# Channel attention on eight cores: the addition of queries and maximum moves from VectorE into TensorE's accumulation, with a ScalarE copy behind it

## The chip, the cores and the metric

The kernel runs on the 8 cores of one Trainium2 chip. The metric is the device time of one execution in microseconds, that of the slowest core. Times are given as the median of several executions with the lowest and the highest. The profile shows one execution on the slowest of its cores. Engines are TensorE (PE, its weight loads PEld), VectorE (DVE), ScalarE (ACT), GpSimd (POOL) and SyncE (SP), which issues DMAs.

## The reference

The model is four layers, each a cross attention and a feed-forward part, on `x` of 16 x 128 x 256 with a context of the same shape. The third layer's attention is the one that matters here. Each batch entry's 128 rows are split into 16 heads of 8 rows; the 256 channels attend to each other, so that a head's scores are 256 x 256 with a contraction over only 8 rows:

```python
def _L2_xattn_ref(qkv, y):
    bs, width, length = qkv.shape
    ch = width // N_HEADS
    q = qkv.reshape(bs * N_HEADS, ch, length)
    k = v = y.reshape(bs * N_HEADS, ch, -1)
    scale = 1.0 / math.sqrt(math.sqrt(ch))
    weight = jnp.einsum('bct,bcs->bts', q * scale, k * scale)
    weight = jax.nn.softmax(weight.astype(jnp.float32), axis=-1)
    a = jnp.einsum('bts,bcs->bct', weight, v)
    return a.reshape(bs, -1, length)
...
x = x + jnp.tanh(g_xattn[2]) * _L2_xattn_ref(_layernorm(x, axis=-1), ctx_2048)
```

## The kernel before

Each core has 256 of the 2048 rows, as `NT` = 2 tiles of 128 rows by 256 channels. The program is a sequence of phases, each written as a block with one instruction list per engine; semaphores order the engines among each other, and within an engine the written order holds. The phase in question is `channel_attention_phase`, from line 1407; the trace has it from about 146 to 192 us. A gated feed-forward phase follows, whose weights GpSimd splits during this phase (L1484, L1486).

A core has 32 heads of this attention, worked on in `NU` = 8 rounds u of `NBLK` = 4 heads. A head m takes 32 partitions of the array and of the tiles (`head(m)`). In these 32 rows stand three parts of 8 rows of queries (`qs`) and keys (`kst`), and one row (`MAXROW` = 24) that is one in the keys and carries minus the maximum of the scores in the queries: so the second product of queries and keys gives the scores less their maximum, ready for the exponential.

A round has these steps:

- `scores_for_max(u, m)`, TensorE, L1606: the scores of head m, two matmuls (32 rows of the array, 256 columns), into one of three banks `ps_m`.
- `maximum(u, m)`, VectorE, L1503: minus the maximum over a bank of 512, into a column of `neg_max`.
- `rows_of_max(u)`, TensorE, L1615: two full matmuls of 256 columns, `neg_max` against the two halves of `spread` (an identity in one half, zeros in the other), turn these columns into rows in the first half of the bank `ps_q`.
- `queries_with_max(u)`, VectorE, L1511: `ps_q` plus the queries `qs`, into one of two buffers `qs_max`.
- `scores(u, heads)`, TensorE, L1627: the scores less their maximum, two matmuls a head, into one of three banks `ps_s`. They wait for `qm_ready`, that is for `queries_with_max`.
- `exponentials(u)`, ScalarE, L1572: four of 128 x 512, from `ps_s` to `prob`.
- `values(u)`, TensorE, L1639: 16 matmuls, four heads side by side, into a half of `ps_o`, two rounds later.
- `evacuate(u)`, ScalarE, L1565: that half to `osb`; `transposed(u)`, TensorE, L1648: two transposes into the second half of `ps_q`; `normalise(u)`, VectorE, L1518 and L1519: reciprocal of the sums and the product, into `at`.
- At the end of each tile `result`, L1655, and `added` on VectorE.

The loops over k set the order by hand and interleave five rounds: at step k, TensorE does `transposed(k-4)`, `rows_of_max(k-1)`, filler matmuls (`keep_busy`, L163: 24 of them for k below 3, 4 up to k = 8), `values(k-3)`, `scores_for_max(k, 3)`, then `scores(k-1, 0, 1)`, `scores_for_max(k+1, 0)`, `scores(k-1, 2)`, `scores_for_max(k+1, 1)`, `scores(k-1, 3)`, `scores_for_max(k+1, 2)`. VectorE does `maximum(k, 0)`, `maximum(k, 1)`, `queries_with_max(k-1)`, `maximum(k, 2)`, `normalise(k-4)`, `maximum(k, 3)`. ScalarE does `evacuate(k-3)` and `exponentials(k-1)`. Ahead of the rounds, and once more in step 1, `all_queries` (L1595, L1596) makes the queries, eight full matmuls of 256 columns for a tile, and ScalarE copies them to `qs` (L1560).

The scores of head 3 wait for the exponential of head 0 of the same round, since both use the same one of the three banks `ps_s`:

```python
            for m in heads:
                pe.wait_ge(s_taken, entry(u, m) - 2)
```

Of the kernel before, what the change touches and what calls it, by code (L numbers as in the profile page):

```python
# [16 lines left out]
P = 128  # L17
CH = C // P
# [12 lines left out]
ALU = mybir.AluOpType  # L31
# [19 lines left out]
def wait(eng, sem, value):  # L51

    if value > 0:
        eng.wait_ge(sem, value)


def within(b, count=NT):
    return 0 <= b < count
# [85 lines left out]
def add_tile(nc, dve, g, r, ys, factor, x_done, stats_done):  # L144

    nc.vector.scalar_tensor_tensor(g.x[:, r], ys, factor, g.x[:, r], ALU.mult, ALU.add).then_inc(x_done, 1)
    dve.wait_ge(x_done, r + 1)
    nc.vector.bn_stats(g.stats[:, r], g.x[:, r]).then_inc(stats_done, 1)
# [1251 lines left out]
NBLK = P // BLK  # L1400
NGRP = P // (NBLK * HT)
MAXROW = 3 * HT
VC = HT + 1
NU = NT * NGRP


def channel_attention_phase(nc, ctx, a, g):
# [8 lines left out]
    spread = ph.sb("spread", [P, 2, C], F32R)  # L1416
# [3 lines left out]
    qs = ph.sb("qs", [P, NT, NGRP, C], F32R)  # L1420
    qs_max = ph.sb("qs_max", [P, 2, C], F32R)
# [8 lines left out]
    ps_q = ph.ps("q", [P, 2, C])  # L1430
# [7 lines left out]
    rows_made = ph.sem("rows_made")  # L1438
    qm_ready = ph.sem("qm_ready")
    s_made = ph.sem("s_made")  # L1440
    s_taken = ph.sem("s_taken")
# [9 lines left out]
    def entry(u, m):  # L1451


        return 2 + m if u == 0 else 2 * NT + NBLK * u + m

    def query_entry(r, half):
        return half if r == 0 else 2 + NBLK + half

    def queries_needed(u):
        r, grp = divmod(u, NGRP)  # L1460
        return query_entry(r, grp // 2) + 1
# [7 lines left out]
    with nc.Block(no_gpsimd_drain=True) as block:  # L1469
        @block.sync  # L1470
        def _(sp):
            sp.dma_start(g.swi_raw[:], a["swi_w"].rearrange("n p w -> p n w")).then_inc(g.swi_loaded, 16)
            sp.dma_start(g.unit[:], a["swi_unit"]).then_inc(g.swi_loaded, 16)
            sp.dma_start(g.down[:], a["swi_down"]).then_inc(g.swi_loaded, 16)
            for (name, _), tile in zip(CAUSAL_CONSTS, g.causal):
                sp.dma_start(tile[:], a[name]).then_inc(g.causal_loaded, 16)
# [12 lines left out]
        @block.vector  # L1489
        def _(dve):  # L1490
            norm.on_vector(nc, dve)
            step = Steps(dve, q_steps)
            for r in range(NT):
                step(norm.apply(nc, q[:, r], g.x, r))
                step(nc.vector.tensor_copy(qh[:, r], q[:, r]))
                nc.vector.tensor_tensor(ql[:, r], q[:, r], qh[:, r], ALU.subtract).then_inc(q_ready, 1)
            dve.wait_ge(blanks_ready, 1)
            after = Steps(dve, at_steps)

            def maximum(u, m):  # L1500
                dve.wait_ge(smax_made, NBLK * u + m + 1)
                wait(dve, rows_made, u - 1)
                nc.vector.tensor_reduce(neg_max[:, u % 2, :, m, MAXROW:MAXROW + 1], ps_m[(NBLK * u + m) % 3][:], AX.X,  # L1503
                                        ALU.max, negate=True).then_inc(max_ready, 1)

            def queries_with_max(u):

                r, grp = divmod(u, NGRP)
                dve.wait_ge(rows_made, u + 1)
                wait(dve, s_made, entry(u - 2, NBLK - 1) + 1 if u > 1 else 0)  # L1510
                nc.vector.tensor_tensor(qs_max[:, u % 2], ps_q[:, 0], qs[:, r, grp], ALU.add).then_inc(qm_ready, 1)  # L1511

            def normalise(u):

                r, grp = divmod(u, NGRP)
                dve.wait_ge(ot_made, u + 1)
                ot = ps_q[:, 1].rearrange("p (h m e) -> p h m e", h=2, m=NBLK)
                after(nc.vector.reciprocal(rec[:], ot[:, :, :, HT]))  # L1518
                nc.vector.tensor_tensor(at[:, r, :, grp], ot[:, :, :, 0:HT],  # L1519
                                        rec[:].rearrange("p h (m o) -> p h m o", o=1)  # L1520
                                        .to_broadcast([P, 2, NBLK, HT]), ALU.mult).then_inc(at_ready, 1)

            def added(r):
                dve.wait_ge(xt_made, r + 1)
                add_tile(nc, dve, g, r, ps_m[r][:, 0], g.gates[:, 2:3], x_done, stats_done)

            for k in range(NU + 4):
                if k < NU:
                    maximum(k, 0)
                    maximum(k, 1)  # L1530
                if within(k - 1, NU):
                    queries_with_max(k - 1)
                if k < NU:
                    maximum(k, 2)
                if within(k - 4, NU):
                    normalise(k - 4)
                if k < NU:
                    maximum(k, 3)
                if k == NU + 1:
                    added(0)  # L1540
            added(NT - 1)
            dve.wait_ge(stats_done, NT)

        @block.scalar
        def _(act):

            nc.scalar.activation(table[:], g.gates[:, 0:1], ACT.Exp)
            for h in range(2):
                for n in range(2):
                    nc.scalar.activation(spread[:, h, n * P:(n + 1) * P], g.ident[:], ACT.Identity,  # L1550
                                         scale=1.0 if n == h else 0.0).then_inc(spread_ready, 1)
            blank = g.ident[:].rearrange("p (o c) -> p o c", o=1).to_broadcast([P, 2 * 2, P])
            nc.scalar.activation(neg_max[:].rearrange("p u n m e -> p (u n) (m e)"), blank, ACT.Identity,
                                 scale=0.0).then_inc(blanks_ready, 1)

            def queries_taken(r):
                for half in range(2):
                    e = query_entry(r, half)
                    act.wait_ge(s_made, e + 1)
                    nc.scalar.copy(qs[:, r, 2 * half:2 * half + 2], ps_s[e % 3][:]).then_inc(s_taken, 1)  # L1560

            def evacuate(u):
                act.wait_ge(av_made, u + 1)
                wait(act, ot_made, u - 1)
                nc.scalar.copy(osb[:, u % 2], ps_o[:, u % 2]).then_inc(o_ready, 1)  # L1565

            def exponentials(u):
                wait(act, av_made, u - 2)
                for m in range(NBLK):
                    e = entry(u, m)  # L1570
                    act.wait_ge(s_made, e + 1)
                    nc.scalar.activation(prob[:, u % 3, m], ps_s[e % 3][:], ACT.Exp).then_inc(s_taken, 1)  # L1572

            queries_taken(0)
            for k in range(1, NU + 3):
                if within(k - 3, NU):
                    evacuate(k - 3)
                if k - 1 < NU:
                    exponentials(k - 1)
                if k == 1:  # L1580
                    queries_taken(1)

        @block.tensor
        def _(pe):
# [24 lines left out]

            def rows_of_max(u):  # L1610

                wait(pe, qm_ready, u)
                pe.wait_ge(max_ready, NBLK * (u + 1))
                for n in range(CH):
                    ins = nc.tensor.matmul(ps_q[:, 0], neg_max[:, u % 2, n].rearrange("p m e -> p (m e)"), spread[:, n],  # L1615
                                           start=(n == 0), stop=(n == CH - 1))
                ins.then_inc(rows_made, 1)

            def scores(u, *heads):
# [46 lines left out]
            for k in range(NU + 4):  # L1666
                if within(k - 4, NU):
                    transposed(k - 4)
                if within(k - 1, NU):
                    if k == 1:  # L1670
                        pe.wait_ge(spread_ready, 4)
                    rows_of_max(k - 1)
# [805 lines left out]
```

## Time and profile before

| | us |
|---|---|
| median of 3 runs | 272.52 |
| lowest, highest | 271.88, 272.90 |
| the profiled execution's own time | 272.02 |
| its span on the slowest core, core 0 | 270.2 |
| spans of its other cores | 264.7 to 269.1 |
| busy in the span: TensorE, VectorE, ScalarE, GpSimd | 219.8, 169.5, 132.7, 112.6 |

The span goes from the first to the last instruction of a core; the execution's own time is a little more, since it has what lies around the span. Busy time is no measure of what binds: an engine can be busy in a stage beside one that holds everything up. Rows of the trace give an instruction's start in us from the span's start, its duration, its engine and line, what it writes and reads (`out<-in`), and in brackets the idle time of the engine just before it with the operation that ended it. Matmuls are pipelined, so that their durations overlap; the distance between starts is what one takes of the engine. A row with x4 is four instructions in a row, and its duration reaches from the start of the first to the end of the last.

### The profile page before, as it was taken

To read this page: it belongs to the slowest core of one execution; us is meant where nothing else is said; L and a number is where in the kernel's file an instruction comes from. 1 tells how busy PE (TensorE), PEld (TensorE's weight loads), DVE (VectorE), ACT (ScalarE), POOL (GpSimd) and SP (SyncE) were. 2 spreads that over 40 slices of the span, in tenths; PEclk is the share of its full clock that TensorE was granted. 3 is DMA by queue.
4 is the path that set the end of the run, shared out by engine and by line. 5 is a ranking of instruction groups with operands and counts; after the bars stand their busy time and mean duration, and the time that the engine had idled before them with its cause. 6 is when DMAs were issued, how large, how long until landed. Compare 5 with 4: busy or idle time off the path is not lost. (4 is left out here: it accounts for less than half of the span.)

```text
span 270.2 us, 6601 instructions; the slowest of 8 cores (264.7 to 270.2 us)
## 1 busy us (share of the span) xinstructions
PE 219.8 (81%) x2654; PEld 189.9 (70%) x2655; DVE 169.5 (63%) x392; ACT 132.7 (49%) x276; POOL 112.6 (42%) x116
## 2 busy tenths in 40 slices
PE   0177988939989989999998988878798598998962
PEld 0153777835979979999988865545697487887651
DVE  1879888513654477546456668862478555576794
ACT  1666741750634376566424066663166437752711
POOL 1577330891330089888801099200100069004550
PEclk9999999995999999999999999999999999999999
DMA  7999999986030006540003800000000050000001
GB/s 147 286 331 348 329 314 347 325 226 226 2 119 1 2 13 220 184 168 2 0 2 75 321 1 2 2 0 2 0 2 0 0 178 2 4 2 2 0 2 39
DMA packets 9293, 28.57 MB, mean 106 GB/s; under 512 B 1390, under 2 KB 2542, under 8 KB 8240
## 3 DMA queue, kind: packets, MB, share of 16 engines
q1 hardware_dynamic: 9024, 27.33, 31.8%
q0 software_dynamic: 240, 0.83, 1.1%
q8 instruction: 21, 0.34, 0.5%
q14 instruction: 8, 0.07, 0.1%
HBM read 27.90 MB, written 0.26 MB: 104 GB/s over the span
## 5 line engine op out<-in xcount | busy, mean ns | idle before, releaser
L1256 POOL TENSOR_TENSOR experts_low<-ahead_moe_raw,experts_high 128x768 fp32r<-128x768 f32 x18 | 34.9, 1951 | 21.3 <-ACT experts_high L1218 21.3
L163 PE MATMUL wkv_ps_free<-all_ones_bf 128*128 128x128 bf16 x304 | 20.3, 229 | 12.6 <-DVE wkv_shift L467 12.6
L163 PEld LDWEIGHTS wkv_ps_free<-all_ones_bf 128*128 128x128 bf16 x304 | 18.9, 104 | 15.0 <-issue 15.0
L1503 DVE TENSOR_REDUCE ca_neg_max<-ca_ps_m 128x2 fp32r<-128x512 f32 x32 | 20.5, 685 | 5.3 <-PE ca_ps_m L1606 5.3
L1572 ACT ACTIVATE ca_prob<-ca_ps_s 128x512 f32<-128x512 f32 x32 | 16.5, 602 | 9.0 <-PE ca_ps_s L1627 8.3
L1297 DVE TENSOR_TENSOR moe_hid_l<-moe_hid,moe_hid_h 128x512 fp32r<-128x512 f32 x13 | 13.8, 1065 | 8.9 <-ACT moe_hid_h L1241 8.9
L1263 DVE TENSOR_TENSOR moe_silu<-moe_silu,moe_ps_u 128x512 f32<-128x512 f32 x13 | 8.9, 688 | 11.1 <-ACT moe_silu L1224 11.1
L861 POOL TENSOR_TENSOR experts_low<-ahead_moe_raw,experts_high 128x768 fp32r<-128x768 f32 x8 | 15.2, 1931 | 1.2 <-DVE ret_yn L819 1.0
L1359 PE MATMUL moe_ps_y<-experts_high,moe_hid_h 128*128 128x256 f32 x52 | 14.8, 285 | 0.6 <-DVE moe_hid_l L1297 0.6
L1338 PE MATMUL moe_ps_g<-experts_xh,experts_high 128*128 128x256 f32 x52 | 14.2, 294 | 1.3 <-POOL experts_low L1256 1.3
L1218 ACT CAST experts_high<-ahead_moe_raw 128x768 fp32r<-128x768 f32 x18 | 14.9, 829 | 0.4 <-PE moe_ps_y L1359 0.4
L1241 ACT CAST moe_hid_h<-moe_hid 128x512 fp32r<-128x512 f32 x13 | 8.1, 620 | 13.6 <-DVE moe_hid L1284 13.6
L1359 PE MATMUL moe_ps_y<-experts_low,moe_hid_h 128*128 128x256 f32 x52 | 14.7, 283 | 0.0
L1359 PE MATMUL moe_ps_y<-experts_high,moe_hid_l 128*128 128x256 f32 x52 | 14.7, 283 | 0.0
L1873 ACT ACTIVATE causal_prob<-causal_ps_s,causal_neg 128x128 f32<-128x128 f32 x32 | 11.3, 369 | 6.5 <-DVE causal_neg L1805 6.4
L1338 PE MATMUL moe_ps_g<-experts_xh,experts_low 128*128 128x256 f32 x52 | 13.6, 283 | 0.0
L1338 PE MATMUL moe_ps_u<-experts_xh,experts_high 128*128 128x256 f32 x52 | 13.6, 283 | 0.0
L1338 PE MATMUL moe_ps_u<-experts_xh,experts_low 128*128 128x256 f32 x52 | 13.6, 283 | 0.0
L1224 ACT ACTIVATE moe_silu<-moe_ps_g 128x512 f32<-128x512 f32 x13 | 7.8, 596 | 10.3 <-PE moe_ps_u L1338 10.3
L163 PEld LDWEIGHTS ret_ps_bank<-all_ones_bf 128*128 128x128 bf16 x168 | 10.9, 104 | 2.0 <-issue 1.7
L1627 PE MATMUL ca_ps_s<-ca_qs_max,all_kst 32*128 32x256 f32 x64 | 7.9, 324 | 5.4 <-ACT ca_prob L1572 5.4
L163 PE MATMUL ret_ps_bank<-all_ones_bf 128*128 128x128 bf16 x168 | 11.7, 228 | 0.0
(371 smaller groups left out, 671.7 us busy)
## 6 DMA issues: line engine op xcount, KB each, us to landing
ahead_moe_raw<-in_moe_w SPq DMA_DIRECT2D x13, 768.0 KB, 5.4
swi_w_swi_raw<-in_swi_w SPq DMA_DIRECT2D x1, 2304.0 KB, 9.9
wkv_xs<-in_x_all SPq DMA_DIRECT2D x4, 512.0 KB, 7.9
all_v<-in_ctx SPq DMA_DIRECT2D x2, 1024.0 KB, 14.4
all_vt<-in_ctx_t SPq DMA_DIRECT2D x1, 2048.0 KB, 28.3
all_bit_wq<-in_ca_k SPq DMA_DIRECT2D x1, 1024.0 KB, 18.3
ahead_ret_pack<-in_ret_pack SPq DMA_DIRECT2D x1, 1024.0 KB, 21.4
all_bit_raw<-in_bit_gate_w SPq DMA_DIRECT2D x1, 1024.0 KB, 29.1
```

The costliest lines, as they stand in the source:

```text
L163: nc.tensor.matmul(bank[:, 0:P], g.ones_bf[:], g.ones_bf[:], start=True, stop=True)
L861: nc.gpsimd.tensor_tensor(g.low[:, t % RING], g.moe_raw[:, t % RAW], g.high[:, t % RING], ALU.subtract).then_inc(w_low, 1)
L1218: nc.scalar.copy(g.high[:, t % ring], g.moe_raw[:, t % RAW]).then_inc(high_ready, 1)
L1241: nc.scalar.copy(hid_h[:, p % 2], hid[:, p % 2]).then_inc(hid_h_ready, 1)
L1256: nc.gpsimd.tensor_tensor(g.low[:, t % ring], g.moe_raw[:, t % RAW], g.high[:, t % ring], ALU.subtract).then_inc(low_ready, 1)
L1263: nc.vector.tensor_tensor(silu[:, p % 2], silu[:, p % 2], ps_u[p % 2][:], ALU.mult).then_inc(prod_ready, 1)
L1297: nc.vector.tensor_tensor(hid_l[:, p % 2], hid[:, p % 2], hid_h[:, p % 2], ALU.subtract).then_inc(hid_l_ready, 1)
L1338: ins = nc.tensor.matmul(dst[:, cols], wt[:, t % ring, at], xt[:, h], start=(m == 0), stop=(m == 3 * CH - 1))
L1359: ins = nc.tensor.matmul(ps_y[:, r], ht[:, p % 2, at], wt[:, t % ring, 2 * C:3 * C], start=(t == 0 and m == 0 and r == 0), stop=(t == tile ...
L1503: nc.vector.tensor_reduce(neg_max[:, u % 2, :, m, MAXROW:MAXROW + 1], ps_m[(NBLK * u + m) % 3][:], AX.X, ALU.max, negate=True).then_inc(ma ...
L1572: nc.scalar.activation(prob[:, u % 3, m], ps_s[e % 3][:], ACT.Exp).then_inc(s_taken, 1)
L1873: nc.scalar.activation(prob[:, n % 2, i], ps_s[n % 2][:, i], ACT.Exp, bias=neg[:, u:u + 1], accum_out=total[:, u:u + 1]).then_inc(prob_rea ...
```

## The change

`queries_with_max` leaves VectorE. Its addition is done by TensorE: `rows_of_max` first multiplies an identity (the first 128 columns of `spread`) with the queries into `ps_q`, and the two matmuls of the rows of maximum accumulate on it. ScalarE then copies the sum to `qs_max`, ahead of `evacuate` in its list of each step. `normalise` gets a further wait, for the copy of four rounds later (in the same step k), since both read the bank `ps_q`. The new matmul stands ahead of the wait for the maxima and behind the wait for the copy of the round before.

```diff
@@ VectorE
-            def queries_with_max(u):
-
-                r, grp = divmod(u, NGRP)
-                dve.wait_ge(rows_made, u + 1)
-                wait(dve, s_made, entry(u - 2, NBLK - 1) + 1 if u > 1 else 0)
-                nc.vector.tensor_tensor(qs_max[:, u % 2], ps_q[:, 0], qs[:, r, grp], ALU.add).then_inc(qm_ready, 1)
-
             def normalise(u):
 
                 r, grp = divmod(u, NGRP)
                 dve.wait_ge(ot_made, u + 1)
+                dve.wait_ge(qm_ready, min(u + 4, NU))
                 ot = ps_q[:, 1].rearrange("p (h m e) -> p h m e", h=2, m=NBLK)
...
                 if k < NU:
                     maximum(k, 0)
                     maximum(k, 1)
-                if within(k - 1, NU):
-                    queries_with_max(k - 1)
-                if k < NU:
                     maximum(k, 2)
@@ ScalarE
+            def queries_with_max(u):
+                act.wait_ge(rows_made, u + 1)
+                wait(act, s_made, entry(u - 2, NBLK - 1) + 1 if u > 1 else 0)
+                nc.scalar.copy(qs_max[:, u % 2], ps_q[:, 0]).then_inc(qm_ready, 1)
+
...
             for k in range(1, NU + 3):
+                if k - 1 < NU:
+                    queries_with_max(k - 1)
                 if within(k - 3, NU):
                     evacuate(k - 3)
@@ TensorE
             def rows_of_max(u):
 
+                r, grp = divmod(u, NGRP)
                 wait(pe, qm_ready, u)
+                pe.wait_ge(s_taken, queries_needed(u))
+                nc.tensor.matmul(ps_q[:, 0], spread[:, 0, 0:P], qs[:, r, grp], start=True, stop=False)
                 pe.wait_ge(max_ready, NBLK * (u + 1))
                 for n in range(CH):
                     ins = nc.tensor.matmul(ps_q[:, 0], neg_max[:, u % 2, n].rearrange("p m e -> p (m e)"), spread[:, n],
-                                           start=(n == 0), stop=(n == CH - 1))
+                                           start=False, stop=(n == CH - 1))
                 ins.then_inc(rows_made, 1)
```

## Rows read from the trace of the kernel before

**Rows 1.** The page, its first line: the slowest core's span.
```profile
span 270.2 us, 6601 instructions; the slowest of 8 cores (264.7 to 270.2 us)
```

**Rows 2.** Busy time in the stretch 160 to 182 us, core 0: (x) counts instructions.
```profile
core 0: us, PE busy (x) PEld busy (x) DVE busy (x) ACT busy (x) POOL busy (x), PEclk, DMA share, GB/s
160.00:182.00 22.00, 18.01 (x233) 11.52 (x232) 17.34 (x37) 14.26 (x29) 10.57 (x9) 1.00 0.01 2
```

**Rows 3.** Who waited for whom, 149 to 192 us: total us, times, longest.
```profile
PE ca_ps_s L1627 <- ACT ca_prob L1572: 5.4, 8, 0.9
DVE ca_neg_max L1503 <- PE ca_ps_m L1606: 5.3, 8, 2.2
DVE ca_qs_max L1511 <- PE ca_ps_q L1615: 3.6, 6, 1.5
...
PE ca_ps_q L1648 <- ACT ca_osb L1565: 1.0, 2, 0.5
...
PE ca_ps_m L1655 <- DVE ca_at L1519: 0.6, 1, 0.6
```

**Rows 4.** Groups by line, 149 to 194 us: busy us, mean ns, idle before.
```profile
L1503 DVE TENSOR_REDUCE ca_neg_max<-ca_ps_m 128x2 fp32r<-128x512 f32 x32 | 20.5, 685 | 5.3 <-PE ca_ps_m L1606 5.3
L1511 DVE TENSOR_TENSOR ca_qs_max<-ca_ps_q,ca_qs 128x256 fp32r<-128x256 f32 x8 | 3.4, 424 | 3.6 <-PE ca_ps_q L1615 3.6
...
L1565 ACT COPY ca_osb<-ca_ps_o 128x256 f32<-128x256 f32 x8 | 3.0, 373 | 10.9 <-PE ca_ps_o L1639 10.9
L1560 ACT CAST ca_qs<-ca_ps_s 128x512 fp32r<-128x512 f32 x3 | 1.7, 590 | 0.0
...
L1615 PE MATMUL ca_ps_q<-ca_spread,ca_neg_max 128*128 128x256 f32 x16 | 3.9, 326 | 0.0
```

**Rows 5.** Timeline of one round: start us, duration us, engine, line, operation, idle before.
```profile
171.65 2.07 ACT L1572 ACTIVATE ca_prob<-ca_ps_s 128x512 f32<-128x512 f32 x4
...
172.39 0.35 PE L1627 MATMUL ca_ps_s<-ca_qs_max,all_kst 32*128 32x256 f32 x1 [0.65 <-ACT ca_prob L1572]
...
173.11 0.48 PE L1615 MATMUL ca_ps_q<-ca_spread,ca_neg_max 128*128 128x256 f32 x2
...
173.43 0.40 PE L163 MATMUL ca_ps_o<-all_ones_bf 128*128 128x128 bf16 x4
173.63 0.42 DVE L1511 TENSOR_TENSOR ca_qs_max<-ca_ps_q,ca_qs 128x256 fp32r<-128x256 f32 x1 [0.20 <-PE ca_ps_q L1615]
...
173.76 1.05 PE L1639 MATMUL ca_ps_o<-ca_prob,all_va 128*9 128x256 f32 x16
173.97 0.68 DVE L1503 TENSOR_REDUCE ca_neg_max<-ca_ps_m 128x2 fp32r<-128x512 f32 x1
174.57 0.20 DVE L1518 RECIPROCAL ca_rec<-ca_ps_q 128x8 f32<-128x8 f32 x1
...
174.75 0.40 PE L1627 MATMUL ca_ps_s<-ca_qs_max,all_kst 32*128 32x256 f32 x3
...
174.88 0.37 ACT L1565 COPY ca_osb<-ca_ps_o 128x256 f32<-128x256 f32 x1 [1.16 <-PE ca_ps_o L1639]
...
175.28 1.29 DVE L1503 TENSOR_REDUCE ca_neg_max<-ca_ps_m 128x2 fp32r<-128x512 f32 x2 [0.26 <-PE ca_ps_m L1606]
175.39 1.09 ACT L1572 ACTIVATE ca_prob<-ca_ps_s 128x512 f32<-128x512 f32 x2
```

**Rows 6.** Timeline, three matmuls of the query projection, each 128x256 fp32r.
```profile
147.87 0.28 PE L1595 MATMUL ca_ps_s<-ca_qh,all_ca_sel 128*128 128x256 f32 x1
...
147.99 0.28 PE L1596 MATMUL ca_ps_s<-ca_ql,all_ca_sel 128*128 128x256 f32 x1
...
148.11 0.28 PE L1595 MATMUL ca_ps_s<-ca_qh,all_ca_sel 128*128 128x256 f32 x1
```

**Rows 7.** Timeline of an early round with the long filler.
```profile
158.50 1.51 PE L163 MATMUL ca_ps_o<-all_ones_bf 128*128 128x128 bf16 x24
...
159.95 0.40 PE L1627 MATMUL ca_ps_s<-ca_qs_max,all_kst 32*128 32x256 f32 x3
```

## The prediction

> **What bounds the kernel now.** I began with the page's first line and with the profiled execution: 272.02 us, of which the slowest core's span is 270.2 us [rows 1]; the other 1.8 us lie around the span. The edit touches one phase, channel attention, so the shares of the whole span decide nothing here. I took the busy time of its steady stretch, 160 to 182 us: in 22.00 us TensorE is busy for 18.01, VectorE for 17.34, ScalarE for 14.26, at a granted clock of 1.00, that is at the 2.4 GHz level [rows 2]. TensorE and VectorE are too close to be told apart by shares, so the next view is who waited for whom. The reader is to see that the two relations are not alike. VectorE waits for TensorE twice over: 5.3 us before its maxima and 3.6 us before the additions of queries and maximum (L1511), the very operation that is removed. TensorE waits for VectorE once, for 0.6 us, at the end of the phase before the last transposes. What TensorE does wait for in every round is ScalarE's first exponential: 5.4 us in 8 waits [rows 3].
>
> Then one round in order of time [rows 5]. From the first exponential at 171.65 to the next at 175.39 is 3.74 us. It goes: the exponential of head 0 (ScalarE, 0.60), and at 172.39 TensorE resumes with the scores of head 3 after 0.65 us idle. From there TensorE has no idle time in the rows: scores, scores for the next maxima, two transposes, the two matmuls of the rows of maximum at 173.11, four fillers at 173.43, sixteen matmuls for the values at 173.76, scores of the next round at 174.75, and with them ready ScalarE starts the next exponential at 175.39. So a round is TensorE's own queue, about 3.0 us, plus one trip to ScalarE and back of about 0.74. VectorE's addition stands beside it: it runs from 173.63 to 174.05, and TensorE first wants its result at 174.75. That is 0.70 us of slack. In the early rounds the slack is as large by another route: 24 fillers from 158.50 hold TensorE until its scores at 159.95 [rows 7].
>
> **Removed from VectorE: 8 additions, 8 x 0.424 = 3.4 us busy [rows 4].** The next VectorE instruction starts 0.34 us after the addition (173.63 to 173.97), so a round gets back 0.34 us. What does VectorE do with it? The maximum of block 2 starts at once, but the maximum of block 3 behind it (175.28, after 0.26 us of idle time) needs scores that TensorE starts only after the values. It is fed by TensorE and cannot start earlier. VectorE works about 3.28 us of a 3.74 us round; after the change about 2.94 with about 0.80 idle. Value on the path: 0.
>
> **Added to TensorE: 8 matmuls with their weight loads.** Each is full array, 256 columns, fp32r, the first of three in its accumulation, and it stands in front of the two of rows_of_max. Its inputs are old: the queries have been there since before the first round, and the bank is free when the earlier round's copy is done, which the two present matmuls already await. TensorE is not waiting at that place in any steady round, so nothing hides it. The price is the start-to-start distance in a stream of its own kind. The query projection, with the same shape and type, starts at 147.87, 147.99, 148.11: 0.12 us each [rows 6]. The mean duration of the present L1615 matmuls, 0.326 us [rows 4], is a latency in which the next one already runs; the pair takes 0.48 together, and the fillers start 0.32 after the pair's start [rows 5]. So 8 x 0.12 = 0.96 us is added. Bounds: below, 0, if the maxima of a round were late and the new matmul ran in their wait; above, the whole 0.326 for each, 2.6 us. I take 0.12, the row of the same kind and shape in a stream, since the new matmul has neighbours of its own form behind it and full-array transposes ahead. The new semaphore wait in front of it (queries copied) was met long ago and costs nothing that I can see in rows; if it does, the upper bound has it.
>
> Beside that row a rule can be laid. The Trainium skill ("TensorE: Matmul & The Clock Gate", Back-to-back issue gap) gives 262 cycles for 256 columns at the warm clock, an estimate of 0.109 us each or 0.87 us for eight; its Single matmul latency gives (398 + 256) / 2.4 = 0.27 us for one that nothing follows, an estimate of 2.2 us. The rule that speaks against the change is the second, and it has a rival of its own below.
>
> **Moved to ScalarE: 8 copies of 128x256 out of the bank.** The nearest row is the copy of the outputs, same shape and source, 0.373 us; the widest bound is the cast of 128x512 to fp32r, 0.590; below, nothing makes it shorter than the 0.34 distance of VectorE's own. I take 0.373 [rows 4]. 8 x 0.373 = 3.0 us on an engine busy 14.26 of 22.00 us. Where does it fall? In the round shown ScalarE's four exponentials end at 171.65 + 2.07 = 173.72. The sum of the bank is ready at 173.11 + 0.48 + 0.12 = 173.71. The two meet, so the copy starts near 173.75 and ends near 174.13, by the bound 174.34. TensorE wants it at 174.75 + 0.12 = 174.87. The slack shrinks from 0.70 to 0.74, 0.53 at the bound: it stays on the order of half a microsecond, and the cost on the path is 0. The copy of the outputs behind it (174.88 after 1.16 us idle) waits for the values anyway and moves only with TensorE [rows 5]. If the cover were gone, each round would pay up to the copy's own 0.37.
>
> **Added wait on VectorE.** Normalise now waits for ScalarE's copy of the newer round. Today it starts at 174.57 behind the maximum of block 2 [rows 5]. With the addition gone it could start 0.34 us earlier, at 174.23; the copy ends near 174.13, so the wait is met or nearly. Queued behind normalise on VectorE is the maximum of block 3, which cannot start before 175.28 + 0.12 anyway; for it to be late the copy would have to end after about 174.9. Who waits for that maximum is TensorE's scores of the next round and the rows of maximum. Cost 0. No DMA is added, moved or passed, and SyncE's and GpSimd's queues are untouched.
>
> **Sum.** 0 (VectorE) + 0.96 (TensorE) + 0 (ScalarE) + 0 (wait) = +0.96 us. Nothing behind the phase absorbs it: at the end TensorE and VectorE run in a chain of short waits (1.0 us for the copied outputs, 0.6 for the normalised ones [rows 3]), and the next phase starts from its result. Against the profiled execution 272.02 + 0.96 = 272.98; that execution is 0.5 below the median shown, so against the median 272.52 + 0.96 = 273.48, forecast **273.5 us**. A difference of 0.5%, 1.4 us, is about what a measurement of this kernel can tell from no change: below 271.2 or above 273.9. The forecast is inside it, on the slow side.
>
> **Rivals.**
> - **The matmul's whole duration (slower).** The new matmul is paid as one that stands alone, because a semaphore wait follows it ahead of the other two. Price 8 x 0.326 = 2.6 us: 275.1. For it: 0.326 is what the L1615 rows show. Against it: waits already stand between the transposes and the pair, and TensorE shows no idle time there. This is the case of the skill's Single matmul latency named above. Chance 0.13.
> - **ScalarE becomes the wait (slower).** One mechanism: the copy sits in ScalarE's queue behind the previous round's four exponentials, and scores of the next round wait for it. It decides from the point where the copy ends after 174.87 in the round shown, that is if it started 0.74 us later than I place it. Price: the copy itself, 8 x (0.12 + 0.37) = 3.9 us: 276.4. Against it: ScalarE is idle 1.16 us right behind the place [rows 5]. Chance 0.06.
> - **VectorE was the bound after all (faster).** 8 x 0.34 = 2.7 us come back and the matmul lies in the wait for the maxima: 269.8. For it: VectorE's 17.34 of 22.00 us. Against it: TensorE's wait list has no VectorE in the rounds, and VectorE idles before L1511 and L1503. Chance 0.05.
> - **It makes no difference.** The matmul runs in a wait for a maximum, or a filler's place gives it back: 272.5. For it: the first and the last round have short waits. Against it: six steady rounds without one. Chance 0.06.
>
> **How the numbers follow.** The forecast's case has 0.70. It spreads by what the runs shown do, 0.6 below and 0.4 above their median: 272.9 to 273.9, with 0.07 of its 0.70 above 273.9. Slower by over 0.5%: 0.07 + 0.13 + 0.06 = 0.26. Within: 0.63 + 0.06 = 0.69. Faster: 0.05. The range takes in the case without effect with the spread of the runs below it, 271.9, and the upper bound of the matmul's price, 275.1; outside stand the third and the second rival, 0.11 together, and the tails.
>
> **What would show it.** Right: L1615's neighbourhood has three matmuls, the pair's fillers start 0.44 after the group's start instead of 0.32, a round lasts 3.86 instead of 3.74, TensorE's wait for the first exponential stays near 5.4 us in total, the phase is about 1 us longer, VectorE's idle time grows by some 3 us, and ScalarE's new copy ends before TensorE's scores. Wrong: rounds at 3.74 or less (the bound was elsewhere), rounds near 4.0 with idle time between the new matmul and the pair (its whole duration is paid), or idle time of TensorE ahead of L1627 put down to the new copy (ScalarE is the wait). A round below 3.74 would make my reading of the waits wrong, not only a size.

## The result, and the profile after

The changed kernel takes 274.15 us, the median of 14 runs (273.15 to 275.81), against 272.49 us for the kernel before in the same measurement: a ratio of 1.0068, 95% interval 1.0045 to 1.0092. In a second measurement on another occasion it was 274.05 against 272.73, ratio 1.0049 (1.0026 to 1.0072). The change makes the kernel slower, by half a per cent or somewhat more. The forecast was 273.5. Some executions fall into a slower state, in which the cores of one die run at a lower granted clock than the others; every ratio leaves them out, and so do the times in the table of experiments, where the kernel before stands at 272.44.

The profiled execution took 273.29 us. Its first line:

```profile
span 271.4 us, 6626 instructions; the slowest of 8 cores (266.7 to 271.4 us)
```

The stretch of steady rounds, on the slowest core, which is core 6 here; it answers to [rows 2]:

```profile
core 6: us, PE busy (x) PEld busy (x) DVE busy (x) ACT busy (x) POOL busy (x), PEclk, DMA share, GB/s
160.00:182.00 22.00, 18.03 (x234) 11.87 (x234) 15.00 (x30) 16.30 (x35) 11.24 (x9) 1.00 0.01 2
```

VectorE's work fell from 17.34 to 15.00 us and ScalarE's rose from 14.26 to 16.30. TensorE, at 18.03, looks as it did. Only the order of time shows what became of it. The waits of the phase, which answer to [rows 3]:

```profile
DVE ca_neg_max L1503 <- PE ca_ps_m L1604: 10.0, 9, 2.2
...
PE ca_ps_s L1628 <- ACT ca_prob L1568: 5.4, 8, 0.9
...
DVE ca_rec L1512 <- ACT ca_qs_max L1556: 2.5, 4, 1.9
```

TensorE's wait for the first exponential is 5.4 us in 8 waits, as before. VectorE's wait ahead of its maxima has grown from 5.3 to 10.0 us, and a new wait of 2.5 us for the copy stands ahead of its reciprocals; the wait of 3.6 us ahead of the additions is gone with them. So 5.3 + 3.6 = 8.9 us of waiting became 10.0 + 2.5 = 12.5: what VectorE was relieved of, 3.4 us, became idle time. One round in order of time, to be held against [rows 5]:

```profile
167.82 2.06 ACT L1568 ACTIVATE ca_prob<-ca_ps_s 128x512 f32<-128x512 f32 x4
...
168.56 0.35 PE L1628 MATMUL ca_ps_s<-ca_qs_max,all_kst 32*128 32x256 f32 x1 [0.64 <-ACT ca_prob L1568]
...
169.08 0.44 PE L1649 MATMUL ca_ps_q<-all_ident,ca_osb 128*128 128x128 f32 x2
...
169.28 0.36 PE L1613 MATMUL ca_ps_q<-ca_qs,ca_spread 128*128 128x256 f32 x1
...
169.48 0.39 PE L1616 MATMUL ca_ps_q<-ca_spread,ca_neg_max 128*128 128x256 f32 x2
...
169.72 0.40 PE L163 MATMUL ca_ps_o<-all_ones_bf 128*128 128x128 bf16 x4
...
169.91 0.37 ACT L1556 CAST ca_qs_max<-ca_ps_q 128x256 fp32r<-128x256 f32 x1
...
170.04 1.05 PE L1640 MATMUL ca_ps_o<-ca_prob,all_va 128*9 128x256 f32 x16
170.38 0.21 DVE L1512 RECIPROCAL ca_rec<-ca_ps_q 128x8 f32<-128x8 f32 x1 [0.18 <-ACT ca_qs_max L1556]
...
171.03 0.40 PE L1628 MATMUL ca_ps_s<-ca_qs_max,all_kst 32*128 32x256 f32 x3
...
171.16 0.37 ACT L1561 COPY ca_osb<-ca_ps_o 128x256 f32<-128x256 f32 x1 [0.88 <-PE ca_ps_o L1640]
...
171.56 2.48 DVE L1503 TENSOR_REDUCE ca_neg_max<-ca_ps_m 128x2 fp32r<-128x512 f32 x4 [0.71 <-PE ca_ps_m L1604]
171.67 2.07 ACT L1568 ACTIVATE ca_prob<-ca_ps_s 128x512 f32<-128x512 f32 x4
```

From exponential to exponential is now 171.67 - 167.82 = 3.85 us, where it was 3.74. TensorE resumes with the scores of head 3 at 168.56, 0.74 behind the exponential's start, as before. Then the group of the bank has three matmuls: L1613 at 169.28, L1616 at 169.48, and the fillers start at 169.72, 0.44 after the group's start against 0.32 before. That is the added 0.12. ScalarE's copy runs from 169.91 to 170.28, right behind the four exponentials, and TensorE asks for its result at 171.03: 0.75 us of slack. Normalise follows the copy at 170.38, and VectorE then has 0.71 us of idle time ahead of its next maximum. The groups of the new and the changed operations:

```profile
L1616 PE MATMUL ca_ps_q<-ca_spread,ca_neg_max 128*128 128x256 f32 x16 | 3.2, 280 | 0.0
L1613 PE MATMUL ca_ps_q<-ca_qs,ca_spread 128*128 128x256 f32 x8 | 3.0, 372 | 0.0
...
L1556 ACT CAST ca_qs_max<-ca_ps_q 128x256 fp32r<-128x256 f32 x8 | 3.0, 376 | 5.0 <-PE ca_ps_q L1616 4.9
```

The new matmul's own duration is 0.372 us, but the next one starts before it has ended. The first of the group stands 0.20 us ahead of the second here, and the whole group of three takes 0.12 more than the group of two did: a third of the duration. The mean duration of the two old matmuls fell from 0.326 to 0.280 us, since the longer one, the first of its group, is now the new one.

### The profile page after: what moved, and what is told of

The parts are those of the page before. It is cut to its first block and busy times, and to the rows that moved or that the text cites. A ratio compares the mean times of both kernels' runs of the same rounds, so it can differ in the third digit from the quotient of the medians.

```text
span 271.4 us, 6626 instructions; the slowest of 8 cores (266.7 to 271.4 us)
## 1 busy us (share of the span) xinstructions
PE 224.0 (83%) x2663; PEld 193.6 (71%) x2663; DVE 166.6 (61%) x384; ACT 135.6 (50%) x284; POOL 112.5 (41%) x116
## 5 line engine op out<-in xcount | busy, mean ns | idle before, releaser
L163 PE MATMUL wkv_ps_free<-all_ones_bf 128*128 128x128 bf16 x304 | 21.1, 234 | 13.0 <-DVE wkv_shift L467 13.0
L163 PEld LDWEIGHTS wkv_ps_free<-all_ones_bf 128*128 128x128 bf16 x304 | 19.6, 106 | 15.5 <-issue 15.4
```

The costliest lines, as they stand in the source:

```text
L163: nc.tensor.matmul(bank[:, 0:P], g.ones_bf[:], g.ones_bf[:], start=True, stop=True)
```

## The experiments

Each kernel was profiled once, on all eight cores. The time of a whole execution scatters by about 1 us, but two intervals inside it do not. From the table on, "exponentials" is the distance from the start of the first to the start of the last of the 32 exponentials, and "phase" that from the first VectorE instruction on `ca_qh` to the first on `swi_in_xn`, which belongs to the feed-forward phase behind; both are read from each core's first and last starts of that tile and averaged over the eight cores. On one kernel the cores agree within 0.3 us (but for one kernel, told below). "Time" is the median of repeated runs, and "ratio" compares them with runs of the kernel before in the same measurement. There the kernel before had a median of 272.76 us beside the next four rows below "changed", 272.53 beside the four after those, and 271.83 beside the last four.

| kernel | exponentials, us | phase, us | time, us | ratio to before, 95% interval |
|---|---|---|---|---|
| before | 28.65 | 48.09 | 272.44 | |
| changed | 29.44 | 48.99 | 274.15 | 1.0068 (1.0045 to 1.0092) |
| changed, again | 29.54 | 49.00 | 274.05 | 1.0049 (1.0026 to 1.0072) |
| matmul only | 29.46 | 48.99 | 273.95 | 1.0043 (1.0019 to 1.0066) |
| paid by fillers | 28.73 | 48.10 | 272.89 | 0.9996 (0.9972 to 1.0021) |
| two matmuls | 30.31 | 49.96 | 275.03 | 1.0082 (1.0055 to 1.0109) |
| before, no fillers | 27.20 | 46.58 | 271.69 | 0.9972 (0.9951 to 0.9992) |
| changed, no fillers | 28.01 | 47.51 | 272.59 | 0.9991 (0.9967 to 1.0015) |
| before, transposes moved | 27.76 | 46.95 | 273.19 | 1.0012 (0.9985 to 1.0039) |
| changed, wait filled | 27.81 | 47.17 | 272.27 | 0.9989 (0.9955 to 1.0023) |
| three copies | 29.48 | 48.96 | 274.13 | 1.0104 (1.0073 to 1.0135) |
| five copies | 32.89 | 52.62 | 278.82 | one run |
| before, moved, no fillers | 26.32 | 45.52 | 270.04 | 0.9929 (0.9904 to 0.9953) |
| changed, filled, no fillers | 26.36 | 45.69 | 269.81 | 0.9927 (0.9897 to 0.9957) |

The exponentials on the slowest core of the kernel before (core 0) and of the changed one (core 6); the last two numbers before the semicolon are the first and the last start, 28.7 and 29.4 us apart:

```profile
L1572 ACT ACTIVATE ca_prob<-ca_ps_s x32: 591/600/622, 155.4 to 184.1; 128x512 f32<-128x512 f32 x32
L1568 ACT ACTIVATE ca_prob<-ca_ps_s x32: 591/600/618, 155.1 to 184.5; 128x512 f32<-128x512 f32 x32
```

**The changed kernel again.** No edit.

> The changed kernel once more, beside the kernel before on one chip. Theory A: the change costs eight matmuls at 0.12 us, some 0.9 us between the start of the phase and its end, and nothing elsewhere; the ratio is 1.0035, and first exponential to last takes 29.4 us on every core against 28.65. Theory B: it costs some 1.9 us, of which half lies outside the phase; the ratio is 1.007 again, and some other stretch is longer on most cores.

The phase is 0.90 us longer on the mean of the cores, in both profiles; so the part inside the phase is settled at theory A's size. The whole time's difference was 1.3 us here and 1.7 in the first measurement. The first interval shuts out 1.0035, the second holds it. What of the surplus is real is taken up behind the experiments.

**The matmul alone**, in the kernel before.

```diff
+                r, grp = divmod(u, NGRP)
                 wait(pe, qm_ready, u)
+                pe.wait_ge(s_taken, queries_needed(u))
+                nc.tensor.matmul(ps_q[:, 0], spread[:, 0, 0:P], qs[:, r, grp], start=True, stop=True)
                 pe.wait_ge(max_ready, NBLK * (u + 1))
```

> The kernel before with the added matmul alone; the two matmuls of the rows of maximum overwrite its result and VectorE still adds the queries, so the output is as before. Theory A (the matmul is the whole cost): first exponential to last 29.4 us, the time that of the changed kernel. Rival (the copy on ScalarE or the new wait on VectorE carries a part): under 29.4 us, and a time between the two kernels.

The tile of the exponentials on this kernel's slowest core, 155.0 to 184.4:

```profile
core 2 of [0, 1, 2, 3, 4, 5, 6, 7], span 272.2 us
engine op xcount: duration ns min/median/max, first and last start us, forms
L1572 ACT ACTIVATE ca_prob<-ca_ps_s x32: 591/600/617, 155.0 to 184.4; 128x512 f32<-128x512 f32 x32
```

29.4 us on that core, 29.46 on the mean, a phase of 48.99, and a ratio of 1.0043 beside 1.0049. The matmul by itself does all that the whole change does inside the phase. The copy on ScalarE, the addition taken from VectorE and the wait in normalise add up to nothing that these intervals show.

**Paid by fillers**: the changed kernel with two fillers fewer in each round.

```diff
                 if k < 3:
-                    keep_busy(nc, g, ps_o[:, 0], 12)
+                    keep_busy(nc, g, ps_o[:, 0], 11)
                 elif k - 3 < NU:
                     wait(pe, o_ready, k - 3)
-                    keep_busy(nc, g, ps_o[:, (k - 3) % 2], 2 if k <= NU else 8)
+                    keep_busy(nc, g, ps_o[:, (k - 3) % 2], 1 if k <= NU else 8)
```

> The changed kernel with two filler matmuls fewer in each round (2 instead of 4, 22 instead of 24 in the first three steps). Two fillers take 0.11 us, the added matmul 0.12. Theory A: first exponential to last back at 28.7 us, and the time that of the kernel before within 0.2 us (ratio 1.000). Theory B (a cost outside the phase that comes with the change): the phase is back, the time is still 0.9 us over.

```profile
core 7 of [0, 1, 2, 3, 4, 5, 6, 7], span 271.7 us
...
L1568 ACT ACTIVATE ca_prob<-ca_ps_s x32: 592/602/620, 155.3 to 184.0; 128x512 f32<-128x512 f32 x32
```

The phase is back at 48.10 us and the ratio at 0.9996. With TensorE's queue as long as before, everything else in the change costs nothing that the measurement can see; the interval goes 0.28% down and 0.21% up. This shuts out theory B's 0.9 us (0.33%), a cost outside the phase that comes with the change whatever TensorE does. A cost of under 0.6 us there it does not shut out.

**Two matmuls**: the new one issued twice, the first with `stop=True`.

```diff
+                nc.tensor.matmul(ps_q[:, 0], spread[:, 0, 0:P], qs[:, r, grp], start=True, stop=True)
                 nc.tensor.matmul(ps_q[:, 0], spread[:, 0, 0:P], qs[:, r, grp], start=True, stop=False)
```

> The changed kernel with the added matmul issued twice. Theory A: 0.12 us more in each round, first exponential to last 30.2 us, the time 0.9 us over the changed kernel (ratio to before 1.007 if the changed one's is 1.0035). Rival (a matmul's whole latency of 0.28 is paid): 31.4 us.

```profile
core 2 of [0, 1, 2, 3, 4, 5, 6, 7], span 272.8 us
...
L1568 ACT ACTIVATE ca_prob<-ca_ps_s x32: 591/600/619, 154.5 to 184.8; 128x512 f32<-128x512 f32 x32
```

30.3 us on this core, and on the mean of the cores the phase is 0.97 us longer than with one: 0.12 for each of eight. The latency of 0.28 or more is not what a further matmul costs here.

**Without fillers**, both kernels: the four fillers of each round from k = 3 to k = 8 are left out.

```diff
-                    keep_busy(nc, g, ps_o[:, (k - 3) % 2], 2 if k <= NU else 8)
+                    keep_busy(nc, g, ps_o[:, (k - 3) % 2], 0 if k <= NU else 8)
```

> The kernel before without the four fillers of each of the rounds from k = 3 to k = 8; the twelve pairs of the first three steps and the last ones stay. Theory A (a round is TensorE's queue plus the trip to the first exponential): 6 x 0.22 = 1.3 us less, first exponential to last 27.3 us. Rival (VectorE's addition is the next bound close behind): less than half of that comes back, because scores then wait for the addition.

> The changed kernel without the same fillers. Theory A: still one matmul a round behind the kernel before without fillers, 28.1 us from first exponential to last. Rival (the change pays once TensorE is relieved, since VectorE has 0.34 us less to do): as fast as the kernel before without fillers, or faster.

27.20 and 28.01 us for the exponentials. What is taken from TensorE's queue comes back in the phase, 1.5 us in either kernel, a little more than the 1.3 that I had put; and the changed kernel stays 0.93 us behind. VectorE's relief pays nothing here either. In the whole time the kernel before gains 0.28% by it.

**The wait for the exponential as a place.** TensorE idles 0.65 us a round ahead of the scores of head 3. In the kernel before, the two transposes go there; in the changed one, transposes and added matmul. The edit of the changed kernel:

```diff
-                if within(k - 4, NU):
-                    transposed(k - 4)
...
+                if within(k - 3, NU):
+                    transposed(k - 3)
+                if 1 <= k < NU:
+                    queries_in_bank(k)
                 if within(k - 1, NU):
                     scores(k - 1, 3)
```

`queries_in_bank` is the new matmul with its two waits, taken out of `rows_of_max`; for round 0 it stays ahead of it. The kernel before gets the two removed and the first two added lines alone.

> The kernel before with the two transposes of a round issued one place earlier, before the scores of head 3, into TensorE's 0.65 us of waiting for the first exponential. Theory A: the transposes take 0.20 us of TensorE's queue outside a wait now and none then; a round gets 0.1 to 0.2 shorter, 0.6 to 1.2 us in all, less what the change from 32-row to full-array matmuls and back takes, if it does not fit in the wait. Rival (the wait is not free room): no shorter or longer.

> The changed kernel with the two transposes and the added matmul issued before the scores of head 3, so that both lie in TensorE's wait for the first exponential. Theory A: the added matmul costs nothing there and the transposes' place is won too; rounds of 3.86 become about 3.55, first exponential to last near 27.5 us, the time 1 us under the kernel before and 2 under the changed one. Rival: the wait does not hold them, first exponential to last over 28.6.

A round of the changed kernel with the wait filled:

```profile
169.68 2.06 ACT L1568 ACTIVATE ca_prob<-ca_ps_s 128x512 f32<-128x512 f32 x4
...
169.71 0.44 PE L1651 MATMUL ca_ps_q<-all_ident,ca_osb 128*128 128x128 f32 x2
...
169.90 0.36 PE L1612 MATMUL ca_ps_q<-ca_qs,ca_spread 128*128 128x256 f32 x1
...
170.42 0.35 PE L1630 MATMUL ca_ps_s<-ca_qs_max,all_kst 32*128 32x256 f32 x1 [0.15 <-ACT ca_prob L1568]
...
170.94 0.50 PE L1618 MATMUL ca_ps_q<-ca_spread,ca_neg_max 128*128 128x256 f32 x2
...
173.25 1.09 ACT L1568 ACTIVATE ca_prob<-ca_ps_s 128x512 f32<-128x512 f32 x2
```

From 169.68 to 173.25 is 3.57 us. The transposes at 169.71 and the matmul at 169.90 now lie under the first exponential, and of the idle time ahead of the scores at 170.42 there is 0.15 left. The exponentials take 27.81 us in all, where the kernel before with its transposes moved has 27.76: in that place the added matmul costs 0.05 us in the whole run of rounds, not 0.8, and 0.2 in the phase, with the first round's matmul, which stays outside the wait, in it. It is the same matmul; only where TensorE meets it differs. The whole time did not follow in either kernel: 1.0012 and 0.9989, with intervals of 0.3% to either side, for a phase that is 1.1 and 0.9 us shorter. I had expected 1 us less, and 27.5 us for the exponentials of the second kernel rather than 27.81. What became of the missing gain is taken up behind the experiments.

**More copies on ScalarE**: two or four copies of the bank into a scratch tile, ahead of the copy that the scores need.

```diff
+                for i in range(2):
+                    nc.scalar.copy(pad[:, 2 * u + i], ps_q[:, 0])
                 nc.scalar.copy(qs_max[:, u % 2], ps_q[:, 0]).then_inc(qm_ready, 1)
```

> The changed kernel with two further copies of the bank on ScalarE ahead of the one that scores wait for, into a scratch tile. Each copy takes some 0.34 us in a row, so the last ends 0.68 later. Theory A (slack of about 0.7 us ahead of the scores): at most 0.05 us a round, first exponential to last 29.5 to 29.9. Rival (ScalarE is tight already): 0.68 more in each round, near 34 us.

> The same with four further copies, 1.36 us later. Theory A: the slack of 0.7 is gone and the rest, 0.6 to 0.7 us, is paid in each round: first exponential to last 33.5 to 34.5 us, with TensorE idle ahead of the scores until the copy. If the slack is larger than that, less.

With three copies the exponentials take 29.48 us, as with one: two further copies a round lie wholly in the slack. With five, on core 0:

```profile
168.28 2.07 ACT L1571 ACTIVATE ca_prob<-ca_ps_s 128x512 f32<-128x512 f32 x4 [0.37 <-PE ca_ps_s L1631]
...
170.37 1.20 ACT L1558 COPY ca_pad<-ca_ps_q 128x256 f32<-128x256 f32 x4
...
170.50 1.05 PE L1643 MATMUL ca_ps_o<-ca_prob,all_va 128*9 128x256 f32 x16
171.43 0.41 ACT L1559 CAST ca_qs_max<-ca_ps_q 128x256 fp32r<-128x256 f32 x1
...
171.90 0.59 PE L1631 MATMUL ca_ps_s<-ca_qs_max,all_kst 32*128 32x256 f32 x5
...
172.49 2.07 ACT L1571 ACTIVATE ca_prob<-ca_ps_s 128x512 f32<-128x512 f32 x4 [0.37 <-PE ca_ps_s L1631]
```

The four extra copies start at 170.37 and the needed one at 171.43: 0.265 us apart, less than the 0.34 I had put. The scores start at 171.90, and a round is 4.21 us. So of 4 x 0.265 = 1.06 us, 4.21 - 3.85 = 0.36 is paid, and the slack is 0.70 us, as read from the changed kernel's rows (0.75). The total was below my expectation, 31.9 to 32.1 us on six of the cores against 33.5 to 34.5, by the distance between copies. The mean of 32.89 in the table has cores 6 and 7 in it, with 37.4 and 33.8. The three copies' ratio of 1.0104 rests on four runs; its time, 274.13, is that of the changed kernel, and it is the kernel before that was at 271.83 there.

**Moved and without fillers**, both kernels: the two edits together.

> The kernel before with the transposes moved into the wait and without the four fillers of the steady rounds. TensorE's round would be 3.35 us, VectorE's work in it 3.28. Theory A: first exponential to last 26.4 us; by itself 2.2 us less than the kernel before. Rival (VectorE binds first and the addition is on the path now): over 26.8.

> The changed kernel with transposes and added matmul in the wait and without the four fillers. Theory A (the change gives TensorE nothing, and its matmul is free in the wait): the same as the kernel before so treated, 26.4 to 26.6 us. Rival (once TensorE is relieved, VectorE's 0.34 us a round pay): 0.3 us or more under it.

26.32 and 26.36 us, a phase 2.6 and 2.4 us shorter than that of the kernel before, and both are faster than it by 0.7%, 270.04 and 269.81 us. A round of the first takes 3.32 us (its exponentials start at 166.09 and 169.41 on the slowest core), near VectorE's 3.28 us of work in the kernel before, and even there the relief of VectorE does not show: the rival of 0.3 us or more is out. The copy on ScalarE does not hide a gain there either: it ends at 170.81 in a round of the second kernel on core 2, and the scores that need it start at 171.16.

```profile
170.41 0.40 ACT L1556 CAST ca_qs_max<-ca_ps_q 128x256 fp32r<-128x256 f32 x1
...
171.16 0.40 PE L1630 MATMUL ca_ps_s<-ca_qs_max,all_kst 32*128 32x256 f32 x3
```

These versions beat both kernels; between them there is no difference.

## Why the prediction came out as it did

- **What bounds a round: right.** TensorE's queue plus one trip to ScalarE. Rounds went from 3.74 to 3.85, and leaving fillers out or moving transposes shortened them.
- **The price of the matmul: right.** 0.12 us each, 0.96 in sum; the phase grew by 0.90 in both profiles and by a further 0.97 with a second matmul. The mean duration of L1615 that I carried as the upper bound has no part in it.
- **VectorE's gain: right, 0.** Its two waits of 8.9 us became 12.5, 3.6 us more against the 3 or so expected. Both probes that would have let it pay, TensorE relieved by fillers and by the moved transposes, show no gain.
- **ScalarE: right on the slack, wrong on one bound.** I put 0.74 us of slack; the rows show 0.75 and the five copies 0.70. But the sentence that nothing makes a copy shorter than 0.34 is wrong: copies in a row start 0.265 apart. The forecast took 0.373, so nothing hung on it. The slack that "shrinks from 0.70 to 0.74" does not shrink by these figures: the later scores give the copy back what ScalarE's queue takes.
- **The added wait: right, 0.** It is met at 170.38, and 0.71 us of idle time follow it on VectorE.
- **The sum against the whole time: short.** The step that missed is that the time of the slowest core moves by what the phase moves. The phase moved by 0.90 for the 0.96 put, but the time moved by 1.7 us in one measurement and by 1.3 in the other. The range held it, but my likeliest class, within 0.5%, had 0.69, and by the ratios the change lies at the edge of 0.5% or over it; only the 0.26 for slower had it.

Where the other 0.4 to 0.7 us are is settled in part. The time is that of the slowest of eight cores, so the mean span of the eight, taken over all the executions of a ratio, is a steadier measure. In the second measurement it rose by 1.16 us with the change (standard error 0.16), by 0.81 (0.22) with the matmul alone, by 0.04 (0.16) where fillers paid, and by 1.96 (0.27) with two matmuls, where the phase grew by 0.91, 0.90, 0.01 and 1.87. So the mean core moves by what the phase moves, as far as these errors tell. Of the surplus of the second measurement, 1.38 - 0.91 = 0.47 us by the means of its executions, 0.25 is in the mean span, within its error, and the rest in how far the slowest core stands behind the mean. For the first measurement the spans of the kernel before are not on record.

The cores differ by more than the change is worth. Ahead of the phase, where the edit touches nothing, they are already apart: in the kernel before the phase starts between 140.6 and 145.9 us, and in 10 of the 14 profiles the slowest core is the one on which it starts last. Behind the phase, two stretches have no fixed length. From the phase's end to the first causal scores the cores take between 25.2 and 27.1 us, and from the first VectorE instruction on `bit_xn` to the end between 23.7 and 25.0. In the kernel before, core 2 took 25.3 us in the first of these and core 5 took 26.5. The windows of core 2, then of core 5 (busy times of TensorE, weight loads, VectorE, ScalarE, GpSimd, then the granted clock):

```profile
206.00:212.00 6.00, 4.64 (x69) 4.45 (x69) 3.02 (x11) 2.32 (x3) 0.74 (x2) 1.00 0.12 15
212.00:218.00 6.00, 4.97 (x51) 4.18 (x48) 3.46 (x8) 2.04 (x10) 4.08 (x11) 1.00 0.48 186
```

```profile
206.00:212.00 6.00, 4.79 (x41) 4.56 (x42) 2.38 (x8) 1.31 (x2) 0.00 (x0) 0.72 0.00 0
212.00:218.00 6.00, 6.00 (x73) 5.40 (x74) 3.32 (x11) 2.02 (x3) 3.25 (x9) 1.00 0.65 201
```

Core 5 was granted 0.72 on average from 206 to 212 us, a mix of the 2.4 and 1.2 GHz levels, after a stretch (200 to 206) in which TensorE was busy for 2.91 of 6 us; core 2, as little busy in the same stretch, kept 1.00. Whether a core meets the lower level there differs from core to core within one execution. On the 112 cores of the 14 profiles the lengths fall into groups, and the mean granted clock of the stretch tells the groups apart. The first stretch took 25.2 or 25.3 us on the 20 cores at 1.00, 25.7 to 26.2 on the 45 at 0.93, 26.3 to 26.6 on the 31 at 0.94, and 27.0 or 27.1 on the 16 at 0.87; so a core that kept 1.00 was always the quickest, though 0.93 goes with less than 0.94. The last took 23.7 to 24.0 us on the 59 cores at 0.91 or more, and 24.7 to 25.0 on the 53 at 0.81 to 0.85.

Over all eight cores the time behind the phase had a mean of 77.0 us in the kernel before and 77.25 and 77.36 in the two profiles of the changed one, but also 77.15 in the one paid by fillers and 77.75 in the one with the wait filled. With one profile a kernel, 0.3 us of difference there is not told from the draw. That this draw, and not the change, makes up the surplus is argued, not shown. It covers only part of what the moved transposes lost: their mean span fell by 0.65 us (0.15) where the phase is 1.14 us shorter, and that of the kernel before without fillers by 0.93 (0.21) for 1.51. Where that half microsecond goes stays open.

## What to carry to other kernels

Moving work off an engine pays only if some engine waits for it: look up who waits for whom before weighing busy times, and here TensorE's list had VectorE in it for 0.6 us in the whole phase. A matmul in a stream costs the distance between starts, 0.12 us for 256 columns of fp32r, and it costs that where the queue is never idle and almost nothing in a wait that is there anyway; so when an operation must be added to a full queue, look for its idle slot first. When a whole-kernel ratio is as small as its scatter, measure the interval inside the phase on all eight cores: that told 0.1 us. Compare the mean span of the cores as well, since the slowest one is in part a draw.

## What the runs showed of the hardware

With five copies a round, the granted clock fell inside the phase on cores 6 and 7, which it did on no core of any other kernel profiled here. Core 6, in stretches of 4 us (columns as above, the clock third from the end):

```profile
152.00:156.00 4.00, 3.58 (x28) 2.88 (x26) 2.58 (x4) 3.05 (x6) 3.86 (x4) 0.91 0.00 0
156.00:160.00 4.00, 3.41 (x38) 3.04 (x37) 0.89 (x2) 2.31 (x7) 3.90 (x3) 0.67 0.00 0
160.00:164.00 4.00, 3.56 (x40) 2.29 (x40) 2.87 (x5) 3.69 (x11) 3.85 (x4) 1.00 0.03 6
164.00:168.00 4.00, 4.00 (x39) 2.37 (x41) 1.74 (x5) 3.10 (x9) 1.83 (x1) 0.69 0.00 0
168.00:172.00 4.00, 3.54 (x29) 2.49 (x27) 2.49 (x4) 3.04 (x8) 0.00 (x0) 0.50 0.00 0
172.00:176.00 4.00, 3.54 (x33) 1.95 (x22) 2.33 (x6) 2.74 (x8) 0.00 (x0) 0.50 0.00 0
176.00:180.00 4.00, 3.99 (x37) 2.17 (x36) 1.23 (x4) 2.30 (x8) 0.00 (x0) 0.61 0.02 4
180.00:184.00 4.00, 3.36 (x37) 2.25 (x37) 2.66 (x7) 3.71 (x10) 0.00 (x0) 1.00 0.00 0
```

The clock fell twice: once near 156 us, and again behind a stretch at 1.00 (160 to 164) in which TensorE's records show it busy for 3.56 of 4 us. Core 0, which kept 1.00 to the end of the phase, was busy for 3.55 in the same stretch, so the busy share ahead of the fall does not tell the two cores apart. From 168 to 176 us core 6 was at 0.50, the 1.2 GHz level; its busy times there are of matmuls that themselves take longer. The exponentials took 37.4 us on core 6, against 32.0 on core 0 with the same program, and the clock is the difference that the rows show. Two cores of eight fell and six did not, so what tips it isn't shown.
